# Two-layer graph attention on 4096 nodes: the second share's group work placed further behind its tiles, and the last block and its groups regrouped

### What does this kernel compute?

```python
def _L1_gnn_ref(x, adj, W, a):
    h = x @ W
    e_src = h @ a[:D, 0]
    e_dst = h @ a[D:, 0]
    e = e_src[:, None] + e_dst[None, :]
    e = jnp.where(e > 0, e, NEG_SLOPE * e)
    att_logits = jnp.where(adj > 0, e, MASK_VAL)
    attention = jax.nn.softmax(att_logits, axis=1)
    h_prime = attention @ h
    return jax.nn.elu(h_prime)
x = _layernorm(x + _L0_gnn_ref(x, adj, ...), axis=-1)
x = _layernorm(x + _L1_gnn_ref(x, adj, L1_gnn_W, L1_gnn_a), axis=-1)
```

### Which lines change?

In the second share ScalarE and VectorE do the group work behind other tiles. Counted by the tile j that was made just before, for group g: invert moves from 4g+3 to 4g+9, the elu parts from 4g+4 to 4g+12, finish from 4g+5 to 4g+14, and norm from 4g+10 to 4g+19, that of group 4 behind the last tile. The block that TensorE multiplies group by group grows from five tiles to seven. Copy, projection and inversion of the last three groups are done by halves. ScalarE normalizes both tiles of each half of them, except for the very last half, where VectorE still takes one. The flag that selects the fallback moves one pair of tiles earlier on TensorE, and behind all tiles on VectorE.

```diff
--- before.py
+++ after.py
@@ -46,9 +46,11 @@
 PARTS = ((0, 3), (3, NB))
 NC = len(PARTS)
 DEEP = 9
-LATE = 5
+LATE = 7
+AHEAD = 9
+LATE_HALVES = 2 * NB2
 BANK_OF = (4, 0, 1, 2, 3, 5, 6, 7)
-FLAG_PAIR = PAIRS - 3
+FLAG_PAIR = PAIRS - 4
 EARLY = 6
 PLAIN = 5
 WARM = 6
@@ -309,6 +311,10 @@
 
             return first_feats[:, j, :] if j < 2 else feats_all[:, j, :]
 
+        def late_count(g, h):
+
+            return 2 * (g - NB) + h + 1
+
         def pair(g, h):
 
             return slice(GROUP * g + 2 * h, GROUP * g + 2 * h + 2)
@@ -342,8 +348,9 @@
                              y[:, rows(g), :].rearrange("p (q b) f -> p q (b f)", b=2)).then_inc(out_done, 16)
             for g in range(NB, GROUPS):
                 for h in range(2):
-                    sp.wait_ge(normed_act, 2 * (g - NB) + h + 1)
-                    sp.wait_ge(normed_dve, 2 * (g - NB) + h + 1)
+                    sp.wait_ge(normed_act, late_count(g, h))
+                    if late_count(g, h) == LATE_HALVES:
+                        sp.wait_ge(normed_dve, 1)
                     sp.dma_start(out_rows[:, 2 * g + h:2 * g + h + 1, :],
                                  y[:, pair(g, h), :].rearrange("p (q b) f -> p q (b f)", b=2)).then_inc(out_done, 16)
             sp.wait_ge(flag_ready, 1)
@@ -495,10 +502,16 @@
                 act.wait_ge(ring_used, 4 * (29 if g < 4 else 30 if g < NB else STEPS))
                 nc.scalar.activation(sums_of(g), spread_at(g), ACT.Exp, scale=0.99).then_inc(grown, 1)
 
-            def sums_off(share):
-                for g in (0, 2, 4) if share == 0 else (share,):
+            def sums_off():
+                for g in (0, 2, 4):
                     act.wait_ge(acc_done, g + 1)
                     nc.scalar.copy(sums_of(g), acc_of(g)).then_inc(sums_act, 1)
+
+            def late_sums(g):
+                act.wait_ge(acc_done, g + 1)
+                for h in range(2):
+                    half = slice(2 * P * h, 2 * P * (h + 1))
+                    nc.scalar.copy(sums_of(g)[:, half], acc_of(g)[:, half]).then_inc(sums_act, 1)
 
             def features(j):
                 to = feats(j)
@@ -538,7 +551,7 @@
                 last.then_inc(out_act, 1)
 
             def late_elu_parts(g, h):
-                act.wait_ge(linv_ready, g + 1)
+                act.wait_ge(linv_ready, NB + late_count(g, h))
                 for n in (2 * h, 2 * h + 1):
                     last = nc.scalar.activation(y[:, GROUP * g + n, :], slots(g)[:, n, 0:D], ACT.Exp,
                                                 scale=linv[:, GROUP * g + n:GROUP * g + n + 1])
@@ -548,10 +561,12 @@
                 last.then_inc(late_parts, 1)
 
             def late_norm(g, h):
-                act.wait_ge(late_shift, 2 * (g - NB) + h + 1)
-                t = GROUP * g + 2 * h
-                nc.scalar.activation(y[:, t, :], y[:, t, :], ACT.Identity, bias=shift[:, t:t + 1], scale=rstd[:, t:t + 1]
-                                     ).then_inc(normed_act, 1)
+                act.wait_ge(late_shift, late_count(g, h))
+                first = GROUP * g + 2 * h
+                for t in (first, first + 1) if late_count(g, h) < LATE_HALVES else (first,):
+                    last = nc.scalar.activation(y[:, t, :], y[:, t, :], ACT.Identity, bias=shift[:, t:t + 1],
+                                                scale=rstd[:, t:t + 1])
+                last.then_inc(normed_act, 1)
 
             def elu_parts(g):
                 act.wait_ge(linv_ready, g + 1)
@@ -651,26 +666,27 @@
                 first_share(j, j % 2)
             second_share(0)
             second_share(1)
-            sums_off(0)
+            sums_off()
             for j in range(2, TILES):
                 second_share(j)
-                if j % 4 == 0 and j // 4 <= NB:
-                    elu_parts(j // 4 - 1)
-                if j % 4 == 2 and 2 <= j // 4 <= NB + 1:
-                    norm(j // 4 - 2)
-            sums_off(NB)
+                if (j - AHEAD - 3) % 4 == 0 and 0 <= j - AHEAD - 3 < 4 * NB:
+                    elu_parts((j - AHEAD - 3) // 4)
+                if (j - AHEAD - 10) % 4 == 0 and 0 <= j - AHEAD - 10 < 4 * (NB - 1):
+                    norm((j - AHEAD - 10) // 4)
+            late_sums(NB)
             late_elu_parts(NB, 0)
             late_elu_parts(NB, 1)
-            sums_off(NB + 1)
+            norm(NB - 1)
+            late_sums(NB + 1)
+            late_elu_parts(NB + 1, 0)
             late_norm(NB, 0)
-            late_elu_parts(NB + 1, 0)
+            late_elu_parts(NB + 1, 1)
             late_norm(NB, 1)
-            late_elu_parts(NB + 1, 1)
-            sums_off(GROUPS - 1)
+            late_sums(GROUPS - 1)
+            late_elu_parts(GROUPS - 1, 0)
+            late_elu_parts(GROUPS - 1, 1)
             late_norm(NB + 1, 0)
-            late_elu_parts(GROUPS - 1, 0)
             late_norm(NB + 1, 1)
-            late_elu_parts(GROUPS - 1, 1)
             late_norm(GROUPS - 1, 0)
             late_norm(GROUPS - 1, 1)
 
@@ -862,6 +878,11 @@
                 chained(nc.vector.tensor_scalar(linv[:, rows(g)], slots(g)[:, :, D], TINY, None, ALU.max))
                 nc.vector.reciprocal(linv[:, rows(g)], linv[:, rows(g)]).then_inc(linv_ready, 1)
 
+            def late_invert(g, h):
+                dve.wait_ge(projected, NB + late_count(g, h))
+                chained(nc.vector.tensor_scalar(linv[:, pair(g, h)], slots(g)[:, 2 * h:2 * h + 2, D], TINY, None, ALU.max))
+                nc.vector.reciprocal(linv[:, pair(g, h)], linv[:, pair(g, h)]).then_inc(linv_ready, 1)
+
             def finish(g):
 
                 dve.wait_ge(exp_ready, g + 1)
@@ -891,12 +912,15 @@
                     last = nc.vector.bn_aggr(mv[:, t, :], stats[:, t, :])
                 last.then_inc(late_var, 1)
 
-            def late_norm(g, h):
-                n, t = 2 * (g - NB) + h + 1, GROUP * g + 2 * h + 1
+            def late_shifts(g, h):
+                n = late_count(g, h)
                 dve.wait_ge(late_rstd, n)
                 nc.vector.scalar_tensor_tensor(out=shift[:, pair(g, h)], in0=mv[:, pair(g, h), 0], scalar=-1.0,
                                                in1=rstd[:, pair(g, h)], op0=ALU.mult, op1=ALU.mult).then_inc(late_shift, 1)
-                dve.wait_ge(late_shift, n)
+
+            def last_norm():
+                t = TILES - 1
+                dve.wait_ge(late_shift, LATE_HALVES)
                 nc.vector.tensor_scalar(y[:, t, :], y[:, t, :], rstd[:, t:t + 1], shift[:, t:t + 1], ALU.mult, ALU.add
                                         ).then_inc(normed_dve, 1)
 
@@ -1001,28 +1025,31 @@
             sums_off()
             for j in range(2, TILES):
                 second_share(j)
-                if j % 4 == 3 and j // 4 < NB:
-                    invert(j // 4)
-                if j % 4 == 1 and 1 <= j // 4 <= NB:
-                    finish(j // 4 - 1)
-                if j == 2 * FLAG_PAIR + 2:
-                    dve.wait_ge(bad_summed, 1)
-                    nc.vector.tensor_copy(flag[0:1, :], acc_of(0)[0:1, 0:1]).then_inc(flag_ready, 1)
-            invert(NB)
+                if (j - AHEAD) % 4 == 0 and 0 <= j - AHEAD < 4 * NB:
+                    invert((j - AHEAD) // 4)
+                if (j - AHEAD - 5) % 4 == 0 and 0 <= j - AHEAD - 5 < 4 * NB:
+                    finish((j - AHEAD - 5) // 4)
+            dve.wait_ge(bad_summed, 1)
+            nc.vector.tensor_copy(flag[0:1, :], acc_of(0)[0:1, 0:1]).then_inc(flag_ready, 1)
+            late_invert(NB, 0)
+            late_invert(NB, 1)
             late_finish(NB, 0)
             late_finish(NB, 1)
-            late_norm(NB, 0)
-            invert(NB + 1)
-            late_norm(NB, 1)
+            late_shifts(NB, 0)
+            late_invert(NB + 1, 0)
+            late_shifts(NB, 1)
+            late_invert(NB + 1, 1)
             late_finish(NB + 1, 0)
             late_finish(NB + 1, 1)
-            late_norm(NB + 1, 0)
-            invert(GROUPS - 1)
-            late_norm(NB + 1, 1)
+            late_shifts(NB + 1, 0)
+            late_invert(GROUPS - 1, 0)
+            late_shifts(NB + 1, 1)
+            late_invert(GROUPS - 1, 1)
             late_finish(GROUPS - 1, 0)
             late_finish(GROUPS - 1, 1)
-            late_norm(GROUPS - 1, 0)
-            late_norm(GROUPS - 1, 1)
+            late_shifts(GROUPS - 1, 0)
+            late_shifts(GROUPS - 1, 1)
+            last_norm()
 
             dve.wait_ge(flag_ready, 1)
             with dve.If(dve.value_load(flag[0:1, 0:1]) != 0):
@@ -1146,20 +1173,25 @@
                 if g == 0:
                     pe.wait_ge(sums_act, 3)
                     pe.wait_ge(sums_dve, 2)
-                if g == NB:
-                    pe.wait_ge(sums_act, 4)
-                if g > NB:
-                    pe.wait_ge(sums_act, 4 + g - NB)
-                if slot(g) == 2:
-                    pe.wait_ge(flag_ready, 1)
-                elif g - 2 >= NB:
```

(20 more changed lines are left out.)

### What does the profiler show before the change?

The page is one execution under the profiler, slowest core; times in us unless marked ns, Lnnn a source line. Parts: engine busy times, 40 slices in busy tenths (PEclk is TensorE's granted clock), DMA queues, the critical chain, the costliest instruction groups (busy, mean ns, idle before and its releaser), DMA issues.

```text
span 435.5 us, 5522 instructions
## 1 busy us (share of the span) xinstructions
PE 409.8 (94%) x1817; PEld 250.9 (58%) x1817; DVE 339.0 (78%) x618; ACT 340.8 (78%) x428; POOL 62.3 (14%) x85
## 2 busy tenths in 40 slices
PE   6899999999999898999999999999999999998991
PEld 4777888888787677854354444444444444443340
DVE  3898898988989797888587676766676777778756
ACT  3778888989897878798797878787886798888554
POOL 1000020302113020030300000000000233445013
PEclk9999999999999999999999999999999999999996
DMA  7999999999999999300000000000000000001001
GB/s 273 395 409 409 409 408 406 411 407 410 408 410 389 400 368 371 108 1 0 0 0 2 0 0 0 0 2 0 0 0 2 0 26 24 11 14 41 7 23 54
DMA packets 26940, 71.82 MB, mean 165 GB/s; under 512 B 2328, under 2 KB 11806, under 8 KB 26910
## 3 DMA queue, kind: packets, MB, share of 16 engines
q1 hardware_dynamic: 26896, 71.44, 42.7%
q10 hardware_dynamic: 14, 0.00, 0.0%
HBM read 69.34 MB, written 2.10 MB: 164 GB/s over the span
## 4 chain that ended last, share of the span: by engine, by line
PE 58%; DVE 18%; DMA 10%; ACT 8%; SPq 2%; issue 2%; POOL 1%; POOLq 0%; DVEq 0%; ACTq 0%
PE banks L1118 27%; PE banks L1076 19%; DMA store<-in_adj 8%; DVE deep_ring L841 7%; PE banks L1063 5%; PE banks L1131 5%; DMA adj_sb<-in_adj 2%; DVE mask L696 2%; ACT deep_ring L510 2%; DVE ring L841 2%; SPq L337 2%; ACT y L561 1%; PE banks L1091 1%; ACT ring L564 1%; DVE stats L874 1%
## 5 line engine op out<-in xcount | busy, mean ns | idle before, releaser
L1118 PE MATMUL banks<-ring,feats_all 128*128 128x512 f32 x300 | 129.3, 592 | 1.2 <-DVE ring L841 1.2
L1076 PE MATMUL banks<-ring,feat 128*128 128x512 f32 x512 | 125.9, 397 | 0.3 <-ACT ring L472 0.2
L841 DVE SCALAR_TENSOR_TENSOR ring<-ring,store 128x1536 f32<-128x1536 f32 x65 | 94.4, 1492 | 40.5 <-ACT ring L510 40.2
L510 ACT ACTIVATE ring<-grow_a,minus,fac 128x1536 f32<-128x1536 f32 x64 | 92.8, 1453 | 23.7 <-PE banks L1118 22.2
L1076 PEld LDWEIGHTS banks<-ring,feat 128*128 128x128 f32 x512 | 93.5, 188 | 19.3 <-DVE feat L757 0.4
L1118 PEld LDWEIGHTS banks<-ring,feats_all 128*128 128x128 f32 x300 | 56.8, 190 | 72.8 <-issue 64.8
L1131 PE MATMUL banks<-deep_ring,feats_all 128*128 128x512 f32 x180 | 79.9, 596 | 3.0 <-DVE deep_ring L841 3.0
L463 ACT COPY store<-banks 128x2048 uint16<-128x2048 uint16 x31 | 57.8, 1864 | 22.1 <-PE banks L1063 22.1
L472 ACT CAST ring<-store 128x1024 fp32r<-128x1024 uint8 x62 | 63.3, 1047 | 1.1 <-PE banks L1076 0.4
L841 DVE SCALAR_TENSOR_TENSOR deep_ring<-deep_ring,store 128x1536 f32<-128x1536 f32 x30 | 51.4, 1745 | 14.7 <-ACT deep_ring L510 14.7
L1131 PEld LDWEIGHTS banks<-deep_ring,feats_all 128*128 128x128 f32 x180 | 33.2, 190 | 44.0 <-issue 36.0
(11 more groups left out here) (148 smaller groups left out, 294.4 us busy)
## 6 DMA issues: line engine op xcount, KB each, us to landing
store<-in_adj SPq DMA_DIRECT2D x78, 512.0 KB, 12.8
adj_sb<-in_adj SPq DMA_DIRECT2D x50, 512.0 KB, 12.8
x_sb<-in_x SPq DMA_DIRECT2D x4, 512.0 KB, 7.2
out_x<-y SPq DMA_DIRECT2D x5, 256.0 KB, 2.1
out_x<-y SPq DMA_DIRECT2D x6, 128.0 KB, 1.7
store<-in_L_gnn_W_fc SPq DMA_DIRECT2D x1, 64.0 KB, 1.9
store<-in_L_gnn_W SPq DMA_DIRECT2D x1, 64.0 KB, 2.0
store<-in_L_gnn_b_fc ACTq DMA_DIRECT2D x2, 0.5 KB
```

The lines of the kernel that those rows point to most:

```text
L510: nc.scalar.activation(to, source, ACT.Relu, bias=minus1[:, :], scale=fac[:, j:j + 1]).then_inc(excess_ready, 1)
L841: nc.vector.scalar_tensor_tensor(out=r, in0=r, scalar=1.0, in1=m, op0=ALU.add, op1=ALU.mult).then_inc(weights_ready, 1)
L1076: last = nc.tensor.matmul(acc[:, g % 2, :], feat[:, 2 * q + b, part, :], ring1[:, n, b * GROUP * P:(b + 1) * GROUP * P], start=(q == 0 and ...
L1118: ins = nc.tensor.matmul(acc_of(g), feats(j), ring[u][c][:, at_:at_ + BANK], start=j == 0, stop=last)
```

### How long did it take before?

| what | value |
|---|---|
| time, median of 3 runs | 437.6 us (437.54 to 437.9) |
| time of the profiled execution | 437.39 us |
| its span | 435.5 us |
| TensorE busy | 409.8 us (94%) |
| VectorE busy | 339.0 us (78%) |
| ScalarE busy | 340.8 us (78%) |
| GpSimd busy | 62.3 us (14%) |

### Faster or slower?

The kernel now needs 1.1% less time.

| what | before | after |
|---|---|---|
| median of four runs | 437.71 us | 432.51 us |
| runs | 437.54 to 437.9 | 432.38 to 433.12 |
| profiled execution, its span | 437.39, 435.5 us | 433.12, 431.3 us |
| TensorE busy | 409.8 us (94%) | 410.6 us (95%) |
| VectorE busy | 339.0 us (78%) | 337.6 us (78%) |

The ratio is 0.9886, with a 95% interval of 0.9874 to 0.9897: 5.2 us less.

What follows compares the result with a forecast made beforehand. The prediction took TensorE to set the pace in the second share, losing 3.0 us to waits for VectorE's weights. Removing these and 0.75 us behind the last product gave 437.6 - 3.0 - 0.75 = 433.9 us, range 433.0 to 435.6.

Steps and rivals of the forecast that it cites:

- TensorE's waits for masks: Second share: TensorE standing idle for VectorE's weights, 3.0 us in the profile before; all 3.0 us were expected back.
- the tail: Behind the last product: copy from 0.58 to about 0.4 us, projection from 1.16 to 0.58, about 0.75 us less.
- the prediction's own sum: Whole kernel: 437.6 - 3.0 - 0.75 = 433.9 us.
- alternation: Second share: ScalarE and VectorE, neither full, wait for each other in periods of 11.80 us; TensorE then stands 3.0 us.
- The periods: Second share, four tiles and a projection: 11.80 us for the chain of waits against 11.6 us for TensorE.
- a lead: Start of the second share: twelve excess steps run unbroken at 1.69 us against TensorE's 2.66, so the last block finds its weights.
- the ring: Nine slots in the second share, which the early lead was to fill.
- The feared wait: Third projection, behind TensorE's tenth tile, waits 4.6 us for the first group's exponentials: 438.5 us; chance of slower 0.04.

### Why was the prediction wrong in size, and what the gain is made of?

The main cause of the 5.2 us (437.7 to 432.5 us) is that TensorE, which sets the pace in the second share, no longer waits for VectorE's masks: 3.0 us of idle time in the row of its products before, 0.0 after, and about 4.6 us of lost time, as worked out below. Two changes together do that: a copy of a one-word flag left VectorE's queue ahead of the last masks, and the finishing work of the groups was put behind later tiles. With both, and nothing else, the kernel took 433.57 us, 4.0 less than the 437.62 of before beside it. Copying and projecting the last groups by halves, with norms of two tiles, brought 1.2 us more (432.34 us), the longer last block nothing (432.51 us with seven tiles, 432.34 with five).

- **That TensorE's waits for masks would go entirely: right.** They stood at 3.0 us in the page's row of the kernel before and at 0.0 after.

- **That they are worth 3.0 us: wrong, and the step that cost the range.** They cost about 4.6 us. The row counts idle time, from the modelled end of one matmul to the start of the next; what is lost is the start-to-start time beyond the regular step. Two things hide in it. One record lasts 592 ns, but the next may start 430 ns after it, so every wait hides 0.16 us: behind a projection the next product started 1.39 us after the projection's start where 0.89 is regular, 0.50 lost where the row shows 0.33. And the first record behind a wait is longer: 24 records that begin behind one took 10.57 us, without one 10.46. So the first three waits lost 0.6, 0.6 and 1.5 us. At the end the products of tile 27 and of tile 31 started at 407.87 and 413.18 us, 5.31 us apart where four products take 3.44: 1.9 us lost, of which the rows show 1.09. Together that is 4.6 us. (The stretch up to the last copy became 4.7 us shorter; the first two of the three late projections, 1.05 us each where they took 1.14, make up the rest.) With the 4.6 and the tail's 0.6 in place of 3.0 and 0.75 the prediction's own sum gives 437.6 - 4.6 - 0.6 = 432.4 us. The Trainium skill ("TensorE: Matmul & The Clock Gate", sections "Single matmul latency" and "Back-to-back issue gap") gives for one warm bf16 matmul of N columns a latency of (398 + N)/2.4 ns and a step of N/2.4 + 2.5; their difference is by estimate 163 ns, and this trace agrees with 592 - 430 = 162 ns for float32.

- **That the waits come from ScalarE and VectorE waiting for each other in turn: half right.** The prediction laid all 3.0 us to this alternation. It read the total of the waits, not where the five lay. Three come with its period and lost 2.7 us; the other two stood at the last masks and lost 1.9, held back because VectorE waited 1.59 us for the flag's product. Moving the flag alone took the kernel to 435.86 us, 1.8 less. The new places without the flag's move made it slower than before, 440.22 us: VectorE ran ahead, then stood 13.1 us at the flag, and its lead was gone. The prediction did not mention the flag. That the kernel became faster at all, as forecast, was luck in this: the change happened to move both.

- **The periods.** The alternation's 11.80 us was read rightly. TensorE's own was put at 11.6 us, from the busy sum; the chain after shows 11.19. So the shortage was 0.6 us a group, not 0.2. The busy sum counts the overlapping 0.16 us at the end of each run of matmuls, and the longer records behind waits. Where no projection falls into the period, TensorE's own work is 10.30 us and the shortage 1.5: that is the third wait.

- **That a lead fills the ring and carries the last block of seven: right.** ScalarE's early steps ran as one stretch of 17.26 us for eleven, it waited 0.9 us for a free slot later, and the last mask was done at 401.04 us where TensorE wanted it near 405.6. That block makes the lead necessary: it asks for a mask every 0.86 us from tile 25 on. With the group work spaced as changed but begun six tiles earlier, VectorE waited 8.5 us for projections, could not get ahead, and the kernel took 435.04 us; with the steps packed as before but begun late it took 436.33. With a last block of five the same two took 432.65 and 433.17 us. So neither the distance between the steps nor the late start is necessary by itself; the block of seven needs both.

- **The tail: mechanism right, size 0.75 predicted and 0.60 measured.** From the start of the last copy to the end of the last norm it was 8.44 us before and 7.84 after. The copy that the projection waits for went from 0.58 to 0.37 us, but the projection began only 0.12 us sooner behind the copy's start (0.64 to 0.52). The projection that the inversion waits for went from 1.16 to 0.68 us, not to 0.58, as a record's last 0.16 us is not halved. The second inversion and the two-tile norms fitted in, as predicted.

- **A cost of the new places that the sum did not have, and that does not show in it: 0.6 us ahead of the last copy.** With whole groups ScalarE's norm of the fifth group ran until the copy that TensorE's next projection needed could begin at 415.54 us, and TensorE idled 0.37 us; with halves the copy began at 414.83. That wait exists only with the norm in its new place, and only with whole groups. So flag and places gave 4.0 us and not 4.6, and the halves gave 1.2 and not the tail's 0.6. It is read from the kernels with five late tiles.

- **The feared wait did not come.** The third projection would have waited for the first group's exponentials if ScalarE had kept its old pace. ScalarE had them done at 351.3 us, and TensorE projected at 358.9.

Left open: the split of the halves' 1.2 us among copy, projection and two-tile norms was read from timelines and not run apart, and the flag's two moves, its earlier product on TensorE and its later copy on VectorE, were not run apart either.

### What carries over to other kernels?

On an engine that works through its queue in order, a tiny step that waits holds up everything behind it (here a copy of 0.15 us stood 13.1 us in one kernel): look for waits of the helping engine on the bounding one ("flag waits for a product"), not only for the bounding engine's waits on the helper, and place such steps where nothing urgent follows. Read a wait of a pipelined engine as start-to-start time less the regular step, and look where each wait lies before giving all of them one cause. Before work that is taken faster than it is made (here 0.86 us against 1.67 a tile), count the lead in finished tiles at the moment that block begins.

### What did the hardware show beyond that?

With the new places and the flag's copy where it was, TensorE stood idle for 3.17 us, and its granted clock fell to 0.50, which is 1.2 of 2.4 GHz: 0.76 over the stretch from 412 to 414 us, 0.50 from 414 to 418. Four matmul records took 3.78 us instead of 1.98, and the projection behind them 1.93 instead of 1.14. That is 2.6 of the 4.0 us between the profiled execution (441.39 us, the slowest of four with a median of 440.2) and the 437.4 us that had been expected. In the changed kernel with its group work begun six tiles earlier and the fifth norm behind tile 29, idle stretches of 0.54, 2.30 and 0.55 us with one product between each came before a fall to 0.50 (from 410 to 412 us). With 1.29, 0.54, 0.54 and 0.55 us idle in the same way (steps packed as before, begun late), and in the kernel before with two waits of 0.55 us, the granted clock stayed at 1.00. The Trainium skill ("TensorE: Matmul & The Clock Gate", section "What's actually happening") says that the gate has two states, half and full rate; the records of these stretches, 0.50 and 1.00, agree.
